# Token tiles loaded ahead of the weights, with weight staging in buffers of its own

## The edit

The first four token tiles are loaded at the head of the load queue, into the four slots of `xbuf`. The weights are staged in four slots of `big` instead (`big[0:1024]` is where ScalarE's passes write their unused elementwise result), with four semaphores of their own. The memsets move ahead of the casts. ScalarE's first pass waits for its own tile and the memsets, the first transpose for the identity matrix (the last load of the setup), and the first K projection for the cast of the V weights.

```diff
+        def wstg(idx):
+            s = idx % 4
+            return big[:, 1024 + s * 1024: 2048 + s * 1024]
...
         def load_cast(name, dram_ap, rows, cols, dst_ap, idx):
-            sm = wsem[idx % 2]
+            sm = wldsem[idx % 4]
+            lw = [("dve", wcast_t.get(idx - 4, dbg_ms))]
             tl = S.emit("sync", lambda e, d=dram_ap, rows=rows, cols=cols, idx=idx:
-                        e.dma_start(xbuf[0:rows, 2 + idx % 2, 0:cols], d),
-                        waits=[("dve", wcast_t.get(idx - 2, 0))], inc=sm, inc_n=16)
+                        e.dma_start(wstg(idx)[0:rows, 0:cols], d),
+                        waits=lw, inc=sm, inc_n=16)
...
+        xload_t = {}
+        for i0_ in range(4):
+            xload_t[i0_] = S.emit("sync", lambda e, i=i0_: e.dma_start(
+                xbuf[:, i % 4, :], xtile(i)), inc=wsem4[i0_ % 4], inc_n=16)
...
+        t_ident = tdl
...
-                   ("dve", vevac_t.get(s - 1, 0)), ("dve", tvone)]
+                   ("dve", vevac_t.get(s - 1, 0)), ("dve", wcast_t[9])]
...
-            if i in (2, 3):
-                w.append(("dve", wcast_t.get(8 + i, 0)))
-            if i == 0:
-                w += first_eng_waits["sync"]
...
-            if step == 0:
-                emit_xload_A(0)
-                emit_xload_A(1)
...
                 if i == 0:
-                    ln_w += first_eng_waits["vector"] + [("dve", tvone)]
-                ln_stage1(i, xbuf[:, q, :], i % 4, sq_waits=ln_w +
-                          ([("act", 0)] if i else first_eng_waits["scalar"]))
+                    ln_w += [("dve", tvone)]
+                ln_stage1(i, xbuf[:, q, :], i % 4, sq_waits=ln_w)
...
-            if step + 2 < NTILES:
+            if step >= 2 and step + 2 < NTILES:
                 emit_xload_A(step + 2)
...
                 if i == 0:
-                    tw += first_eng_waits["tensor"]
+                    tw += [("wd", t_ident)]
```

More of the change, by code:

```diff
@@ L25 @@
 ENGS = ("sync", "tensor", "vector", "scalar", "gpsimd")
-SEMS = ("pe", "dve", "act", "xa", "xb", "xc", "xd", "g", "zg", "zs", "zs2", "zs3", "zs4", "out", "ou2", "ou3", "ou4", "wd", "od", "zh", "pl", "x2r", "x2b", "x2c")
+SEMS = ("pe", "dve", "act", "xa", "xb", "xc", "xd", "wa", "wb", "wc", "we", "g", "zg", "zs", "zs2", "zs3", "zs4", "out", "ou2", "ou3", "ou4", "wd", "od", "zh", "pl", "x2r", "x2b", "x2c")
 DMA_SEMS = {"xa", "xb", "g", "zg", "zs", "out"}
@@ L227, in transpose8 @@
             return t
-        wsem = ["xa", "xb"]
         wsem4 = ["xa", "xb", "xc", "xd"]
+        wldsem = ["wa", "wb", "wc", "we"]
         wcast_t = {}
+        dbg_ms = 0
+        if debug:
+            S.emit("vector", lambda v: v.memset(big[:], 0.0))
+            dbg_ms = S.emit("vector", lambda v: v.memset(ot[:], 0.0), inc="dve")
+        S.emit("vector", lambda v: v.memset(epsb[:], EPS))
+        S.emit("vector", lambda v: v.memset(ones1[:], 1.0))
+        tvone = S.emit("vector", lambda v: v.memset(vab[:, :, 64:65], 1.0), inc="dve")
+        early_xload = [None]
+        def wstg(idx):
+            s = idx % 4
+            return big[:, 1024 + s * 1024: 2048 + s * 1024]
         def load_cast(name, dram_ap, rows, cols, dst_ap, idx):
-            sm = wsem[idx % 2]
+            sm = wldsem[idx % 4]
+            lw = [("dve", wcast_t.get(idx - 4, dbg_ms))]
             tl = S.emit("sync", lambda e, d=dram_ap, rows=rows, cols=cols, idx=idx:
-                        e.dma_start(xbuf[0:rows, 2 + idx % 2, 0:cols], d),
-                        waits=[("dve", wcast_t.get(idx - 2, 0))], inc=sm, inc_n=16)
+                        e.dma_start(wstg(idx)[0:rows, 0:cols], d),
+                        waits=lw, inc=sm, inc_n=16)
             tc = S.emit("vector", lambda v, r=rows, c=cols, dst=dst_ap, idx=idx:
-                        v.tensor_copy(dst, xbuf[0:r, 2 + idx % 2, 0:c]),
+                        v.tensor_copy(dst, wstg(idx)[0:r, 0:c]),
                         waits=[(sm, tl)], inc="dve")
@@ L249, in load_cast3 @@
         def load_cast3(name, dram3, cols, kdim, dst3, idx):
-            sm = wsem[idx % 2]
-            stg = xbuf[0:128, 2 + idx % 2, 0:cols].rearrange("p (j k) -> p j k", k=kdim)
+            sm = wldsem[idx % 4]
+            stg = wstg(idx)[0:128, 0:cols].rearrange("p (j k) -> p j k", k=kdim)
             tl = S.emit("sync", lambda e, d=dram3, stg=stg: e.dma_start(stg, d),
-                        waits=[("dve", wcast_t.get(idx - 2, 0))], inc=sm, inc_n=16)
+                        waits=[("dve", wcast_t.get(idx - 4, dbg_ms))], inc=sm, inc_n=16)
             tc = S.emit("vector", lambda v, stg=stg, dst=dst3: v.tensor_copy(dst, stg),
@@ L274, in build_nc @@
             waits=[("wd", tdl)], inc="dve")
[L275 to L280, removed]
         S.flush()
@@ L292, in build_nc @@
         dbg_war = {}
-        xload_t = {}
         slabmm_t = {}
@@ L424, in build_nc @@
         for j in range(DCH):
-            sm = wsem[j % 2]
+            sm = wldsem[j % 2]
             tl = S.emit("sync", lambda e, j=j: e.dma_start(
```

## The program it belongs to

```python
x = x + attn(layernorm(x))
x = x + ffn(layernorm(x))
# attn
q = einsum('bnd,hkd->bnhk', r, query_proj)
k = einsum('bmd,dk->bmk', r, key_proj)
v = einsum('bmd,dv->bmv', r, value_proj)
sim = einsum('bnhk,bmk->bnhm', q, k) / sqrt(64)
o = einsum('bnhm,bmv->bnhv', softmax(sim), v)
out = einsum('bnhv,dhv->bnd', o, output_proj)
```

## The kernel as it stood

| what | value |
|---|---|
| measured time, median of 2 runs | 1626.57 us (1621.8 to 1631.35) |
| profiled execution, own time | 1621.95 us |
| profiled execution, span of the slowest core | 1620.4 us |
| PE busy, share of the span | 1149.3 us, 71% |
| ACT busy, share of the span | 1189.1 us, 73% |
| DVE busy, share of the span | 315.2 us, 19% |
| chain that ended last: PE, ACT, issue, DMA, DVE | 40%, 35%, 10%, 7%, 6% |

### Its profile

The page is one execution under the profiler, slowest core; times in us unless marked ns, Lnnn a source line. Parts: engine busy times, 40 slices in busy tenths (PEclk is TensorE's granted clock), DMA queues, the critical chain, the costliest instruction groups (busy, mean ns, idle before and its releaser), DMA issues.

```text
span 1620.4 us, 22027 instructions; the slowest of 8 cores (1613.8 to 1620.4 us)
## 1 busy us (share of the span) xinstructions
PE 1149.3 (71%) x7488; PEld 420.8 (26%) x7488; DVE 315.2 (19%) x456; ACT 1189.1 (73%) x1491; POOL 94.6 (6%) x188
## 2 busy tenths in 40 slices
PE   0588567777777777777777777777777724576565
PEld 0244322222222222222222222222222211232211
DVE  2255420010001100001200011110110013423432
ACT  0754869999999999999999999999999922523310
POOL 0000000000001100000100000010010002000000
PEclk9988679999999999999999999999999967877755
DMA  6232430000003000000300000030000024343342
GB/s 181 94 108 66 135 108 1 1 1 1 1 1 68 15 17 9 9 3 3 82 9 9 9 9 4 8 74 10 9 12 8 3 55 138 132 148 125 109 151 91
DMA packets 33949, 81.83 MB, mean 50 GB/s; under 512 B 10224, under 2 KB 11248, under 8 KB 32880
## 3 DMA queue, kind: packets, MB, share of 16 engines
q1 hardware_dynamic: 25136, 60.88, 13.1%
q0 software_dynamic: 8704, 19.54, 4.0%
HBM read 60.34 MB, written 25.17 MB: 53 GB/s over the span
## 4 chain that ended last, share of the span: by engine, by line
PE 40%; ACT 35%; issue 10%; DMA 7%; DVE 6%; SPq 1%; ACTq 1%; DVEq 0%; POOL 0%; POOLq 0%
ACT ptu L508 31%; PE spb L493 11%; PE oAe L532 7%; PE oBe L532 6%; PE qps L336 3%; PE fo L681 2%; PE op_ps L758 2%; DMA x2d<-big 2%; PE oBo L532 2%; PE spa L493 2%; DMA ot<-r1u 2%; ACT big L186 1%; ACT big L190 1%; DMA xbuf<-wq 1%; PE kps L309 1%
## 5 line engine op out<-in xcount | busy, mean ns | idle before, releaser
L508 ACT ACTIVATE ptu<-spb 128x1024 bf16<-128x1024 f32 x512 | 523.6, 1023 | 75.9 <-PE oBo L532 28.4
L508 ACT ACTIVATE ptu<-spa 128x1024 bf16<-128x1024 f32 x512 | 521.9, 1019 | 17.1 <-PE oBo L532 13.7
L532 PE MATMUL oBo<-ptu,vab 64*65 64x512 bf16 x1024 | 386.4, 377 | 2.9
L532 PE MATMUL oAo<-ptu,vab 64*65 64x512 bf16 x1024 | 385.9, 377 | 0.0
L532 PE MATMUL oAe<-ptu,vab 64*65 64x512 bf16 x1024 | 382.0, 373 | 5.1 <-DVE big L550 5.1
L532 PE MATMUL oBe<-ptu,vab 64*65 64x512 bf16 x1024 | 383.6, 375 | 0.2 <-DVE big L550 0.2
L493 PE MATMUL spb<-qt,k2t 64*128 64x512 bf16 x1024 | 201.8, 381 | 162.4 <-ACT ptu L508 159.1
L493 PE MATMUL spa<-qt,k2t 64*128 64x512 bf16 x1024 | 201.6, 381 | 60.6 <-ACT ptu L508 19.6
L547 DVE COPY big<-oBo 65x512 f32<-65x512 f32 x32 | 22.0, 687 | 841.0 <-PE oBo L532 841.0
L493 PEld LDWEIGHTS spb<-qt,k2t 64*128 64x128 bf16 x1024 | 64.0, 93 | 384.6 <-issue 384.1
L493 PEld LDWEIGHTS spa<-qt,k2t 64*128 64x128 bf16 x1024 | 64.0, 93 | 284.3 <-issue 284.2
(11 more groups left out here) (64 smaller groups left out, 820.7 us busy)
## 6 DMA issues: line engine op xcount, KB each, us to landing
xbuf<-x_own SPq DMA_DIRECT2D x32, 512.0 KB, 4.7
xbuf<-x_oth SPq DMA_DIRECT2D x16, 512.0 KB, 4.3
rcpb<-zscr POOLq DMA_DIRECT2D x64, 128.0 KB, 2.9
x2d<-big POOLq DMA_DIRECT2D x16, 512.0 KB, 5.2
big<-x2d SPq DMA_DIRECT2D x32, 256.0 KB, 4.4
out<-big SPq DMA_DIRECT2D x32, 256.0 KB, 2.7
zscr<-zscr SPq DMA_DIRECT2D x60, 128.0 KB, 4.2
xbuf<-wq SPq DMA_DIRECT2D x8, 512.0 KB, 4.4
```

The lines of the kernel that those rows point to most:

```text
L508: expT[gmc] = S.emit("scalar", lambda s_, gmc=gmc: s_.activation(ptu[:, gmc % 7, :], sp[gmc % 2][:], AF.Exp, scale=0.125), waits=ew, inc=" ...
L532: tgt = S.emit("tensor", lambda te, ob=ob, rg=rg, col=col, mc=mc, gmc=gmc: te.matmul(ob[:], vab[rg:rg + 64, mc, :], ptu[rg:rg + 64, gmc % ...
```

## Measured

The kernel now needs 0.76% less time.

The kernel after takes 1614.15 us (median of 15 runs, 1602.35 to 1632.04) against 1623.14 us before (14 runs); the ratio is 0.9924, 95% interval [0.9898, 0.9949], which is 8.3 to 16.6 us less. The profiled execution took 1604.8 us itself, and its slowest core spans 1603.2 us. In many executions of the kernel after, a pair of cores ran for a while at a lower granted clock and set the time; these are in the median and the ratio, not in the profile.

What follows compares the result with a forecast made beforehand. The prediction took the first 64 us, weight loads then layer norms, as all that changes: 16.4 us less tail at an unchanged setup end, 15.3 us gain with that end at 36 us, so 1611 us, between 1600 and 1621.

Steps and rivals of the forecast that it cites:

- gain of 15.3 us: Start of the kernel: tail cut from 28.8 to 12.4 us, with the setup's end taken as 36 us instead of 34.91.
- The tail: From the setup's end to the first slab of projections: 5.4, 0.9 and 6.04 us, together 12.4 us, before 28.8.
- The end of the setup: Point where VectorE's last weight cast and small work end, so the first normalisation can start: taken as 36 us, before 34.91.
- the pace of before: Setup loads: four more tile loads ahead of the weights at 2.56 us each cost 10.2 us.
- the lower bound: Setup's end at a full DMA share: 24.1 us for the setup plus 7.1 for the four loads, thus 31.2 us.
- The full share: Weight loads with four staging buffers: DMA engines, busy 0.69 before, fully busy, so 34.91 us becomes 24.1.
- The four loads: First four token tiles loaded ahead of the weights: 7.1 us at a full DMA share.
- The attention behind it only moves forward: Attention, behind the changed first 64 us: untouched by the change, only starting earlier.
- The way it might have ended not faster: Query projections: TensorE at its lower level in two of four, 28 us more, ending at 1639 us; slower by over 2%: 0.02.

## Looking back

### Why the prediction was right, and where it was off

**The main cause: ScalarE's norms of the first four tiles run while the weights arrive, and four staging buffers keep the setup from growing meanwhile.** As means over the cores, the stretch from the end of the setup to the first K projection fell from 28.8 to 11.0 us, and the setup ended at 34.4 us instead of 35.2. The first K projection came 18.6 us earlier, the whole span 17.9 us. With the overlap alone taken away, ScalarE's first pass made to wait for the last load of the setup, that stretch was 23.4 us and the first K projection started at 57.2 instead of 45.4 us. With two staging buffers instead of four the setup ended at 43.7 us and the first K projection started at 54.6. With four buffers but the tiles loaded last, it started at 54.1. So each half of the change alone brings about half, 9.4 and 9.9 us of 18.6. The early loads shorten the stretch behind the setup but would lengthen the setup by 8.5 us (43.7 against 35.2); the buffers pay for that.

**The time.** 1611 us was forecast, 1600 to 1621; 1614.15 was measured, with a ratio of 0.9924 [0.9898, 0.9949], faster by 8.3 to 16.6 us. The forecast gain of 15.3 us lies within that, in part by luck. In the profiles the mean span moved by 17.9 us, so the mechanism was worth more than forecast, and pairs of cores at a lower clock, which were not in the forecast, took some of it back in the measured times. The time was also summed from 1626.57 us for the kernel before, the median of two runs; over 14 runs it is 1623.14. A change within 2% had been given 0.92, and it is one.

**The tail.** It was said that behind the setup a tail of 12.4 us stays: 5.4 us from the setup's last operation to a landed tile, 0.9 for the first normalisation, 6.04 from the fifth tile's first pass to the slab. It was 11.7 us on the slowest core of the kernel after (35.94 to 47.64) and 11.0 in the mean. The mechanism was right: ScalarE did wait for the fifth tile, whose load was issued at 36.97 us, behind the first normalisation, which stands behind the last weight cast in VectorE's order. The last part measured 6.05 us. The first two were too long together by 0.7 us, 5.65 instead of 6.3 (35.94 to 41.59): the old 5.4 us held three memsets that the change had moved ahead of the casts, and the normalisation took 0.80 us.

**The end of the setup.** 36 us was taken, between the pace of before (10.2 us more for four loads, 45.1) and a full DMA share (31.2). It was 35.94 on that core, 34.4 in the mean. The value was chosen between the two and not worked out, so that it fits so closely is in part luck. Both terms of the lower bound were too large, with opposite signs. The full share was expected to bring 10.8 us (34.91 to 24.1); four buffers alone, with the tiles loaded last, brought 6.7, and the DMA share of that run was 0.82 in the first 20 us, not 1. The four loads were put at 7.1 us at a full share; they cost 5.9. The Trainium skill, "DMA: Bandwidth & Descriptors", section "Rules for kernel authors", advises to issue a DMA early and to wait for its semaphore late, so that its fixed cost is overlapped. This case agrees: the 5.4 us from the setup's last operation to the first landed tile, which ScalarE waited out before, are gone, since that tile now lands under the weight loads and is in use at 4.61 us. The price was 5.9 us on the setup for the four loads ahead.

**What was read off one core.** The gain of 15.3 us was summed from the slowest core of before alone, with an end of the setup that was put 1.1 us later than before. In the mean the setup ended 0.8 us earlier and the tail was 1.4 us shorter, so the first K projection moved by 18.6 us, not 15.3. At that point the gain was undersized by 3.3 us.

**The gain passed on.** "The attention behind it only moves forward" held nearly: the stretch from the first K projection to attention took 152.6 and 152.7 us, and attention 1088.2 and 1090.1. The measured median moved less than the profile, since in 11 of 15 executions of the kernel after a pair of cores with a granted clock of 0.91 or less is the slowest. The four without such a pair took 1602.35 to 1604.8 us. On cores with a granted clock of 0.914 or more, the mean span over all listed executions was 1616.3 to 1616.6 us before and 1598.7 to 1599.0 after, 17.3 to 17.9 us less.

**The way it might have ended not faster.** TensorE at its lower level in two of the four query projections, for 28 us more, did not come: the four together were busy 55.9 us after, four times 13.98.

### What to carry to other kernels

In a prologue that loads weights and then begins a pipeline, look for an engine that idles through the loads and give it the first work that needs no weights; here ScalarE's 16 us of norms of four tiles went under 34 us of loading. Bytes put ahead of the weights must be paid for, here by more loads in flight: check that the DMA engines have a share left (0.69 here). What remains is set by program order and buffers: the fifth tile still waits for a normalisation that stands behind the last weight cast, and that leaves 11.0 us between the setup and the first projection.

### What the runs showed beside that

**A pair of cores at 0.81 of the clock.** The kernel after ran once more with no edit, and in that second profile the clock of two cores is lower. The view gives the span and mean granted clock of each core; cores 0 to 3 are on one die.

```profile
core 0: 1604.2 us, clock 0.917
core 1: 1596.4 us, clock 0.919
core 2: 1606.1 us, clock 0.905
core 3: 1603.0 us, clock 0.903
core 4: 1601.0 us, clock 0.923
...
```

Busy time by stretch at the start of attention, core 0 and then core 2, PE, PEld, DVE, ACT, POOL, clock, DMA share, GB/s:

```profile
core 0: us, PE busy (x) PEld busy (x) DVE busy (x) ACT busy (x) POOL busy (x), PEclk, DMA share, GB/s
...
230.00:260.00 30.00, 23.65 (x172) 8.13 (x170) 2.74 (x4) 27.61 (x29) 0.99 (x2) 1.00 0.01 1
260.00:290.00 30.00, 23.86 (x174) 8.00 (x168) 2.74 (x4) 27.48 (x29) 0.97 (x2) 1.00 0.01 1
290.00:320.00 30.00, 23.59 (x172) 8.08 (x168) 2.74 (x4) 27.19 (x29) 0.97 (x2) 1.00 0.01 2
...
core 2: us, PE busy (x) PEld busy (x) DVE busy (x) ACT busy (x) POOL busy (x), PEclk, DMA share, GB/s
...
230.00:260.00 30.00, 25.39 (x162) 8.29 (x162) 2.74 (x4) 26.09 (x27) 0.99 (x2) 0.81 0.01 1
260.00:290.00 30.00, 25.32 (x162) 7.99 (x157) 2.74 (x4) 25.71 (x27) 0.97 (x2) 0.82 0.01 1
290.00:320.00 30.00, 23.66 (x168) 8.06 (x168) 2.74 (x4) 27.25 (x28) 0.97 (x2) 1.00 0.01 2
```

Core 2 is granted 0.81 and 0.82 between 230 and 290 us, ScalarE gets through 27 operations in each 30 us of that time where core 0 gets through 29, and at 290 us the clock is full again. First to last exponential took 1095.1 and 1094.8 us on cores 2 and 3, and 1089.7 to 1090.2 on the other six, so the pair lost 5 us. In other executions of the kernel after, such a pair was 10 us and more behind. The Trainium skill, "TensorE: Matmul & The Clock Gate", Part 1, tells of a third level of 13/16 that a peak-current limit sets for a whole die; the 0.81 fits that figure, but here cores 2 and 3 had it while cores 0 and 1 of the same die were granted 1.00, so the limit on a whole die is not what was measured. Why such a pair came in more executions of the kernel after (12 of 19) than of before (3 of 35) was not found.

**Attention takes 2 us more.** In the profiles of all kernels with any part of the change, first to last exponential takes 1090.1 to 1090.6 us in the mean (1091.3 where the pair was slow), in the two profiles of before 1088.2 and 1088.4. On core 1, where every 128 exponentials were compared, the kernel after loses about 0.28 us at six of the eight steps. It loses it at one exponential in each step, before which ScalarE is idle for 0.57 to 0.65 us instead of 0.29 to 0.36. The instructions of ScalarE, TensorE and GpSimd are the same there; what holds that exponential was not found.
